# One drain of GpSimd taken out ahead of the second expert stage

## What was changed

The drain that GpSimd runs after its wait for the copies to out, ahead of its part of the second expert stage, is taken out. The wait stays, and so does everything on the other engines.

```diff
@@ -2106,7 +2106,6 @@
             scatter_tokens(pool, LAST_ROUTED, LAST_ROUTED % 2)
 
             pool.wait_ge(x2_passed, 16 * BATCH)
-            nc.gpsimd.drain()
             pool_experts(pool)
 
         @block.vector
```

## The program it belongs to

```python
x = L0_attn_x
x = x + 0.5 * _L0_ffn_ref(_layernorm(x, axis=-1), Wg, w1, w2)
x = x + _L0_attn_ref(_layernorm(x, axis=-1), wq_w, wq_b, wk_w, wk_b, wv_w, wv_b)
x = x + 0.5 * _L0_ffn_ref(_layernorm(x, axis=-1), Wg, w1, w2)

# _L0_ffn_ref: 16 experts, 256 places each
gate = jax.nn.softmax(xr @ Wg, axis=-1)
idx = jnp.argmax(gate, axis=1)
gates_s = jnp.take_along_axis(gate, idx[:, None], axis=1)[:, 0]
onehot = jax.nn.one_hot(idx, E, dtype=jnp.int32)
loc = jnp.sum((jnp.cumsum(onehot, axis=0) - 1) * onehot, axis=1)
valid = loc < C
...
h = jax.nn.relu(jnp.einsum('ecm,emf->ecf', dispatched, w1))
expert_out = jnp.einsum('ecf,efm->ecm', h, w2)
gathered = expert_out[idx, jnp.minimum(loc, C - 1)]
combined = gathered * (gates_s * valid.astype(x.dtype))[:, None]
```

## Where the time went without the edit

| | before |
|---|---|
| median of 3 executions | 595.71 us (593.56 to 595.95) |
| time of the profiled execution | 595.71 us |
| span of the profiled execution | 593.9 us |
| TensorE matmul busy | 543.1 us (91%) |
| VectorE busy | 436.1 us (73%) |
| ScalarE busy | 367.4 us (62%) |
| GpSimd busy | 367.5 us (62%) |
| granted clock of TensorE, mean | 0.985 |

### Profiler output for the unedited kernel

One profiled execution on the slowest core, in us unless ns is written; L12 is line 12 of the kernel. 1 busy time (PEld: TensorE's weight loads), 2 busy tenths in 40 slices (PEclk: granted clock), 3 DMA queues, 4 the chain that ended last, 5 costly groups with the idle time before them and its releaser, 6 DMA issues.

```text
span 593.9 us, 13325 instructions
## 1 busy us (share of the span) xinstructions
PE 543.1 (91%) x5046; PEld 299.8 (50%) x5046; DVE 436.1 (73%) x941; ACT 367.4 (62%) x524; POOL 367.5 (62%) x576
## 2 busy tenths in 40 slices
PE   9889979999989999999999999999999999999995
PEld 8769878965322323332322332322323232789995
DVE  4844545386988888988988988988999991236663
ACT  2623333112378788888888888888888889134442
POOL 1166768838765685787788788666642604227775
PEclk9889999999899999999999999999999999999998
DMA  9814554122225042042042142131231200125541
GB/s 266 243 36 112 168 183 143 46 80 81 63 87 193 20 131 63 24 133 79 28 131 72 36 132 73 52 100 66 55 100 49 55 20 23 35 65 139 146 128 33
DMA packets 50754, 54.77 MB, mean 92 GB/s; under 512 B 7462, under 2 KB 35903, under 8 KB 50690
## 3 DMA queue, kind: packets, MB, share of 16 engines
q1 hardware_dynamic: 41932, 38.45, 22.3%
q0 software_dynamic: 4096, 8.18, 4.8%
q10 hardware_dynamic: 4662, 7.29, 4.1%
HBM read 32.84 MB, written 18.15 MB: 86 GB/s over the span
## 4 chain that ended last, share of the span: by engine, by line
PE 51%; ACT 16%; POOL 6%; issue 6%; DVE 3%; DMA 0%; POOLq 0%; ACTq 0%; DVEq 0%
ACT probs L1670 15%; PE psum L1684 13%; PE psum L1661 7%; PE psum L1594 6%; PE psum L947 6%; PE psum L927 5%; PE psum L371 4%; DVE neg_max L1607 3%; PE psum L1446 3%; POOL prep_xn L1404 2%; POOL prep_y L1195 1%; PE psum L1462 1%; PE psum L1699 1%; POOL prep_rstd L1396 1%; PE psum L907 1%
## 5 line engine op out<-in xcount | busy, mean ns | idle before, releaser
L1607 DVE TENSOR_REDUCE neg_max<-psum 128x2 f32<-128x1024 f32 x256 | 303.4, 1220 | 34.9 <-PE psum L1594 31.6
L1670 ACT ACTIVATE probs<-psum 128x1024 f32<-128x1024 f32 x256 | 256.8, 1022 | 58.7 <-PE psum L1661 56.1
L1684 PE MATMUL psum<-probs,v_ring 128*32 128x256 f32 x2048 | 164.5, 392 | 5.3 <-issue 3.3
L1594 PE MATMUL psum<-qk_ring 24*128 24x512 f16 x512 | 99.0, 386 | 17.7 <-ACT probs L1670 13.5
L1661 PE MATMUL psum<-qk_ring 26*128 26x512 f16 x512 | 99.8, 386 | 1.3 <-DVE neg_max L1607 0.6
L1661 PEld LDWEIGHTS psum<-qk_ring 26*128 26x128 f16 x512 | 24.1, 91 | 107.8 <-issue 68.9
L1684 PEld LDWEIGHTS psum<-probs,v_ring 128*32 128x32 f32 x2048 | 41.7, 108 | 57.8 <-issue 47.1
L947 PE MATMUL psum<-w_sb,hidden 128*128 128x128 f32 x512 | 66.8, 275 | 0.0
L947 PEld LDWEIGHTS psum<-w_sb,hidden 128*128 128x128 f32 x512 | 64.4, 192 | 1.7
L927 PE MATMUL psum<-slot_xn_t,w_ring 128*128 128x256 f32 x256 | 63.5, 392 | 0.9 <-ACT slot_xn_t L956 0.9
L371 PE MATMUL psum<-counters 128*128 128x256 bf16 x491 | 58.1, 275 | 0.0
(11 more groups left out here) (196 smaller groups left out, 583.7 us busy)
## 6 DMA issues: line engine op xcount, KB each, us to landing
w_ring<-w SPq DMA_DIRECT2D x32, 256.0 KB, 2.9
qk_ring<-qk_rows SPq DMA_DIRECT2D x31, 256.0 KB, 2.6
qk_rows<-parts SPq DMA_DIRECT2D x45, 128.0 KB
proj<-proj SPq DMA_DIRECT2D x24, 128.0 KB, 2.1
slots<-stage ACTq DMA_DIRECT2D x4, 584.0 KB, 3.0
slot_rows<-slots SPq DMA_DIRECT2D x16, 146.0 KB, 2.3
probs<-x SPq DMA_DIRECT2D x8, 256.0 KB, 5.4
y_rows<-new_rows SPq DMA_DIRECT2D x16, 128.0 KB, 2.4
```

The lines of the kernel that those rows point to most:

```text
L1594: i = nc.tensor.matmul(psum[:, ring_bank(("max", q, j)) + pair, :], qk_ring[rows, g, 0, tile * P:(tile + 1) * P], qk_ring[rows, g, 1, :], ...
L1607: nc.vector.tensor_reduce(neg_max[:, q % 2, 2 * par:2 * par + 2, tile], psum[:, bank:bank + 2, :], AX.X, ALU.max, negate=True).then_inc(ma ...
L1670: nc.scalar.activation(probs[:, tile, par::2, :], psum[:, bank:bank + 2, :], ACT.Exp, scale=SCALE).then_inc(scores_used, 1)
L1684: i = nc.tensor.matmul(psum[32 * head:32 * head + 32, BENCH["weighed", pair], columns], v_ring[:, q % QUADS, tile, head, :], probs[:, tile ...
```

## Measured

Change in run time: +1.0%.

| | before | after |
|---|---|---|
| median of 4 executions | 595.83 us (593.56 to 597.12) | 602.13 us (600.64 to 602.89) |
| span of the profiled execution | 593.9 us | 598.8 us |
| GpSimd busy | 367.5 us | 368.6 us |
| last scatter of rows ends | 591.00 us | 590.11 us |
| from there to the end of the span | 2.9 us | 8.7 us |

The ratio is 1.0102 (95% interval 1.0074 to 1.0132): slower by about 6 us, outside the range of 593.2 to 597.2 us. A fourth execution of the kernel before, of 597.12 us, is why its median differs a little from the 595.71 us above.

The account below looks back on a forecast made before the run. TensorE was taken to bound the second expert stage through to the last output matmuls, so 0 us (up to 0.3 us) left the path: no change, 595.4 us, range 593.2 to 597.2 us, 0.84 within 0.5%.

Parts of the forecast that it names:

- GpSimd is held up alone; the power can start 3 us earlier: Start of the second expert stage: without the drain the power begins at about 526.7 us instead of 529.68 us.
- TensorE sets the pace of the stage: Second expert stage: TensorE's placeholder matmuls run until 526.70 us regardless; the next rectification starts perhaps 0.3 us sooner.
- The strongest way to slower: Powers at 526.7 to 529 us disturb VectorE's expert preparation, TensorE starves once, about 3 us later; slower by over 0.5%: 0.07.
- The sum for the end is 0 us: Path to the last output matmuls at 583.78 us: 0 us removed, up to 0.3 us if some leaks through.
- The missing 3.1 us: GpSimd time between spread ready at 526.58 and power at 529.68 us, not explained by data and put down to the drain.

Follow-up runs that it names:

- the kernel with 160: 32 more gathers of 128 rows on GpSimd where the drain stood, against the kernel without the drain: one execution of 638.44 us, kernel before 597.98 us.

## Review

### Why the prediction was wrong

The main cause of the measured outcome: a drain of GpSimd settles the indirect transfers (gathers and scatters) that GpSimd has issued since its last drain, about 0.08 us each up to a total of about 8 us, and the program always ends in a drain. "Settles" stands for this price; what is done in that time no run shows. The drain that was taken out had 96 transfers behind it and took 7.88 us in a stretch where nothing waited for GpSimd. Without it the closing drain had 128 transfers to settle instead of 32, and took 8.41 us instead of 2.67 us with nothing else left to hide it. The debt was carried over from a stretch with slack to the end of the path: the closing drain grew by 5.7 us in the profiled executions, and the medians lie 6.3 us apart (602.13 and 595.83 us). With the drain put back, ahead of the last four token scatters, the closing one cost 3.02 us and the kernel took 596.62 us.

All readings, over eight kernels: transfers since the drain before, and the drain's cost from the end of GpSimd's instruction ahead of it.

| transfers | us |
|---|---|
| 4 | 1.44 |
| 12 | 1.09 |
| 16 | 1.83, 2.10 |
| 32 | 2.67, 2.74 |
| 36 | 3.02 |
| 48 | 4.43 |
| 64 | 5.33 |
| 92 | 7.63 |
| 96 | 7.88, 7.89, 7.93 |
| 128 | 8.41, 8.45 |
| 160 | 7.93 |

Point by point:

- **GpSimd is held up alone; the power can start 3 us earlier.** Right. It started 0.14 us behind the end of VectorE's spread instead of 3.1 us behind it, and nothing came of it.
- **TensorE sets the pace of the stage, so it gains 0 to 0.3 us.** Right for the stage: from the last token scatter to the last row scatter it took 69.41 us before and 69.34 us after.
- **The strongest way to slower is GpSimd's powers disturbing VectorE, with 598.8 us.** Wrong mechanism. VectorE's centring of two 128x128 tiles took 0.48 us before and after, and with the drain moved ahead of the last four token scatters the powers were just as early, yet the kernel took 596.62 us beside 595.79 us for the kernel before (ratio 1.002, 0.9999 to 1.004).
- **The sum for the end is 0 us.** This step failed. I took a drain as a delay that goes away with its instruction. It is work that is put off. The clue stood in the profile of before: the last row scatter ended at 591.00 in a span of 593.9 us, and the chain of waits had a row of GpSimd's queue (POOLq, line 104, 1.42 us) ahead of the last of them. The view of that line would have shown a closing drain of 5.37 us, beginning under the scatters. The sum of the path stopped at the last output matmuls, and nothing behind them had a price.
- **The missing 3.1 us as the drain's price.** Too small. It was only the part that stuck out behind the spread; the drain cost 7.88 us in all.

The rivals for what a drain pays for were told apart by counts. In a kernel with four more drains, a stretch of 350 us and 391 instructions with 48 transfers cost 4.43 us, and one of 49 us with 12 transfers 1.09 us. By elapsed time the first would have cost 5.8 us and the second 2.5 us, by instructions 6.4 and 2.6 us, so it is neither. 200 more GpSimd instructions in the kernel without the drain left the closing one at 8.45 us (8.41 us without them), which agrees but decides little, since that drain is where the price no longer rises. Nor is it a wait for data: one of the four came 12 us after its 32 gathers had landed and still cost 2.74 us. In the kernel with its drain kept, 32 extra gathers of 16 rows each raised the closing drain from 2.67 to 5.33 us, 0.083 us for each, though they carried an eighth of the rows of full ones. A straight line through the 32 and 128 transfers of the first two traces, 0.060 us each, was wrong, because the price stops rising: 160 transfers cost 7.93 us, no more than 96.

Left open: what bounds the price, and where it stops rising; why 128 transfers (8.41 and 8.45 us) cost about 0.5 us more than both 96 and 160 (7.88 to 7.93 us); where the older transfers are settled, as no gather or scatter of the kernel with 160 took over 1.24 us, where the longest of the kernel before took 1.25 us; whether it goes by transfers or by their packets (32 for each here, small or full). The Trainium skill ("DMA: Bandwidth & Descriptors", SWDGE vs HWDGE vs iDMA) says that GpSimd appends the descriptors of its transfers to rings in SBUF. A bound would suit a ring that is settled bit by bit once it has filled, but that is a guess: no run here looked at a ring or changed its size.

### What to carry to other kernels

Before taking a drain of GpSimd away, look for the next one, the one at the program's end included: what the first no longer settles, the next will, at about 0.08 us for each indirect transfer up to some 8 us. A drain in idle time is therefore worth keeping ahead of a tail in which GpSimd finishes last, as long as nothing on the path waits for it; here the drain behind the last four token scatters and the one ahead of them gave the same time within 0.4%. That adding a drain to a kernel gains time is not shown: with four more the kernel took 598.93 us in one execution, though its closing drain fell from 2.67 to 1.83 us. And when a span ends later than the last instruction that the busy rows show, price that gap from the queue's own records before forecasting "no change".

### What the runs showed of the hardware

- A drain of GpSimd took between 1.1 and 8.5 us, by the number of indirect transfers since the last one. It isn't a wait for data: with 32 gathers landed 12 us before, one took 2.74 us. SyncE's closing drain took 7 ns in every kernel.
- The price is about 0.083 us for each transfer of 16 or of 128 rows, read where 32 transfers were added to 32 (2.67 to 5.33 us). Right behind fresh scatters few transfers cost more each (4 of them 1.44 us, 16 of them 1.83 and 2.10 us). It doesn't go by instructions: 391 of them with 48 transfers cost 4.43 us, about 93 with 32 transfers 2.74 us.
- It doesn't go on rising: 7.9 us at 96 transfers, 8.4 us at 128, 7.9 us at 160.
- The Trainium skill ("VectorE: DVE Perf Modes", The DRAIN you can't avoid) puts the drains of preamble and postamble at about 12 ns, constant, on all five engines. SyncE's closing 7 ns are near that. The others on record in the kernel before aren't (VectorE 0.39 us, ScalarE 0.64 us, TensorE 2.20 us, GpSimd 5.37 us, and 11.12 us in the kernel after), and the measurement decides.
